# Two heads of a pair on separate row halves of the matmul array in both score products

### What is the reference?

```python
xn = _layernorm(x)                                    # x: (4, 1024, 128), 16 heads of 8
q, k, v = split(xn @ W_qkv + b_qkv)
bias = slopes[:, None, None] * minimum(idx[None, :] - idx[:, None], 0)
scores = einsum('bhtd,bhsd->bhts', q, k) / sqrt(8) + bias
y = einsum('bhts,bhsd->bhtd', softmax(scores), v)
x = x + y @ W_proj + b_proj + ffn(xn)                 # ffn: 8 experts with LoRA, the 2 best gated
```

### What was edited?

The rows of a pair's first head are moved to partitions 0 to 62 of the stages, those of its second head to partitions 64 to 126. The products of one head contract over 51 or 63 of these rows alone, so `k_stage` needs no zeros, loses its axis of heads, and its memset and semaphore go. The two heads' score products are issued next to each other, region by region. The order of the maximum halves changes from one head after the other to the heads in turn, with other instructions of TensorE between most of them. The queries' and the maxima's loads are split by head, so there are nine loads for each unit in place of seven.

```diff
@@ -48,15 +48,16 @@
 QK = NC * D
 MX = 3
 BR = 12
-MAIN = 2 * (QK + MX)
-ALL = MAIN + 2 * BR
+MAIN = QK + MX
+ALL = MAIN + BR
+HB = P // 2
 STEP = 32
 RING = 3
 PROBS = 8
 LAG = 2
 VP = 32
 MAX_LINKS = 5
-LOADS = 7
+LOADS = 9
 HALVES = 2 * NT * 2
 EPS = 1e-5
 SCALE = 1.0 / float(np.sqrt(D))
...
@@ -69,7 +70,8 @@
 
 
 
-FIRST_HALVES = [(v, a, j, h) for v, a in ((0, 0), (0, 1), (1, 0)) for j in range(NT) for h in range(2)]
+FIRST_HALVES = [(v, a, j, h) for v, js in ((0, range(NT)), (1, range(NT // 2))) for j in js for h in range(2)
+                for a in range(2)]
 FFN_STEPS = 3 * (F // P)
 EARLY_HALVES = {CHUNKS - 2: [0] * 6 + [1] * (FFN_STEPS - 6) + [4] + [1] * CT,
                 CHUNKS - 1: [1] * 2 + [2] * (FFN_STEPS - 2) + [4] + [2] * CT}
...
@@ -263,11 +264,6 @@
                     sp.dma_start(wo[:, :, :], w_o).then_inc(s_w, 16)
                     sp.dma_start(iota[:, :, :], iota_in).then_inc(s_w, 16)
 
-                @block.gpsimd
-                def _(pool):
-
-                    nc.gpsimd.memset(k_stage[:, :, :, :, :], 0.0).then_inc(k_blank, 1)
-
                 @block.vector
                 def _(dve):
                     nc.vector.memset(total[:, 0:1], 1.0).then_inc(s_const, 1)
...
@@ -329,22 +325,21 @@
     q_bias, k_bias = q_rows.bitcast(BF16), k_rows.bitcast(BF16)
 
     def products(a):
-        return slice(a * QK, (a + 1) * QK)
+        return slice(a * HB, a * HB + QK)
 
     def most(a):
-        return slice(2 * QK + a * MX, 2 * QK + (a + 1) * MX)
+        return slice(a * HB + QK, a * HB + MAIN)
 
     def bias(a):
-        return slice(MAIN + a * BR, MAIN + (a + 1) * BR)
+        return slice(a * HB + MAIN, a * HB + ALL)
 
     def stage_fixed(sp):
 
-        sp.wait_ge(k_blank, 1)
         for slot in range(RING):
             for a in range(2):
                 sp.dma_start(q_stage[bias(a), slot], q_bias).then_inc(fixed, 16)
                 for form in range(2):
-                    sp.dma_start(k_stage[most(a), slot, a, form], bits[0, 0:MX]).then_inc(fixed, 16)
+                    sp.dma_start(k_stage[most(a), slot, form], bits[0, 0:MX]).then_inc(fixed, 16)
 
     def stage(sp, t, v):
         u, slot = number(t, v), slot_of(v)
...
@@ -352,41 +347,41 @@
         wait(sp, pv_done, (u - RING + 1) * NT)
         sp.dma_start(factor[:, slot],
                      factors[bass.ds(u % PAIRS, 1)].rearrange("o p a t -> (o p) a t")).then_inc(staged[slot], 16)
-        sp.dma_start(q_stage[0:2 * QK, slot],
-                     q_parts[bass.ds(u, 1)].rearrange("o a c d t -> (o a c d) t")).then_inc(staged[slot], 16)
-        sp.dma_start(q_stage[2 * QK:MAIN, slot], bits[1]).then_inc(staged[slot], 16)
         for a in range(2):
+            sp.dma_start(q_stage[products(a), slot],
+                         q_parts[bass.ds(u, 1), a].rearrange("o c d t -> (o c d) t")).then_inc(staged[slot], 16)
+            sp.dma_start(q_stage[most(a), slot], bits[1, 0:MX]).then_inc(staged[slot], 16)
             sp.dma_start(
-                k_stage[products(a), slot, a],
+                k_stage[products(a), slot],
                 k_parts[bass.ds(u, 1), a].rearrange("o c d t -> (o c d) t").unsqueeze(1).to_broadcast(
                     [QK, 2, T])).then_inc(staged[slot], 16)
             sp.dma_start(
-                k_stage[bias(a), slot, a],
+                k_stage[bias(a), slot],
                 k_bias[bass.ds(u % PAIRS, 1), a].rearrange("o r f t -> (o r) f t")).then_inc(staged[slot], 16)
 
     def max_half(pe, t, v, a, j, h, bank):
 
         u, slot = number(t, v), slot_of(v)
-        if j == 0 and a == 0 and h == 0:
+        if j == 0 and h == 0 and a == 0:
             pe.wait_ge(staged[slot], fill(t, v) * (LOADS * 16))
         if isinstance(u, int) and u == 0 and a == 0 and j == 0 and h == 0:
             pe.wait_ge(fixed, 16 * RING * 6)
         for s0, s1, form, rows in regions_by_keys(j, h):
             ins = nc.tensor.matmul(
                 psum[:, bank, s0 - h * 512:s1 - h * 512],
-                q_stage[0:rows, slot, j * P:(j + 1) * P],
-                k_stage[0:rows, slot, a, form, s0:s1], start=True, stop=True)
+                q_stage[a * HB:a * HB + rows, slot, j * P:(j + 1) * P],
+                k_stage[a * HB:a * HB + rows, slot, form, s0:s1], start=True, stop=True)
         ins.then_inc(half_ready, 1)
 
     def first_half(pe, v, a, j, h, bank):
 
-        wait(pe, half_used, v * HALVES + (a * NT + j) * 2 + h - 1)
-        max_half(pe, 0, v, a, j, h, bank + h)
+        wait(pe, half_used, v * HALVES + (j * 2 + h) * 2 + a - 1)
+        max_half(pe, 0, v, a, j, h, bank + a)
 
     def reduce_half(dve, t, v, a, j, h, bank):
 
         u, slot = number(t, v), slot_of(v)
-        dve.wait_ge(half_ready, u * HALVES + (a * NT + j) * 2 + h + 1)
+        dve.wait_ge(half_ready, u * HALVES + (j * 2 + h) * 2 + a + 1)
         nc.vector.tensor_reduce(negmax[:, slot, a, j, h:h + 1], psum[:, bank, :], AX_X, ALU.max,
                                 negate=True).then_inc(half_used, 1)
         if a == 1 and j == NT - 1 and h == 1:
...
@@ -398,7 +393,8 @@
     def stage_maxima(sp, t, v):
         u, slot = number(t, v), slot_of(v)
         wait(sp, mt_copied, u + 1)
-        sp.dma_start(q_stage[2 * QK:MAIN, slot, :], m_rows[:, :]).then_inc(m_staged[slot], 16)
+        for a in range(2):
+            sp.dma_start(q_stage[most(a), slot, :], m_rows[a * MX * NT:(a + 1) * MX * NT, :]).then_inc(m_staged[slot], 16)
 
     def stage_values(pool, t, v):
         u, slot = number(t, v), slot_of(v)
...
@@ -960,10 +956,10 @@
 
         def half_of(t, v, i, k):
 
-            j, h = 2 * (i % CT) + k // 2, k % 2
+            a, h = k % 2, k // 2
             if i < CT:
-                return None if beyond(t, v + 1) else (t, v + 1, 1, j, h)
-            return None if beyond(t, v + 2) else (t, v + 2, 0, j, h)
+                return None if beyond(t, v + 1) else (t, v + 1, a, i + CT, h)
+            return None if beyond(t, v + 2) else (t, v + 2, a, i - CT, h)
 
         def beyond(t, v):
             return isinstance(t, int) and v >= UNITS
...
@@ -1028,21 +1024,20 @@
 
             @block.tensor
             def _(pe):
-                def scores(t, v, i, c, a):
+                def scores(t, v, i, c):
 
                     u, slot = number(t, v), slot_of(v)
                     n = 2 * i + c
-                    if n == 0 and a == 0:
-                        pe.wait_ge(m_staged[slot], fill(t, v) * 16)
-                    if a == 0:
-                        wait(pe, e_ready, u * TILE_STEPS + n - 1)
+                    if n == 0:
+                        pe.wait_ge(m_staged[slot], fill(t, v) * 32)
+                    wait(pe, e_ready, u * TILE_STEPS + n - 1)
                     for t0, t1, form, rows in regions_by_queries(i, c):
-                        ins = nc.tensor.matmul(
-                            psum[:, 2 * c + a, t0 - c * 512:t1 - c * 512],
-                            k_stage[0:rows, slot, a, form, i * P:(i + 1) * P],
-                            q_stage[0:rows, slot, t0:t1], start=True, stop=True)
-                    if a == 1:
-                        ins.then_inc(s_ready, 1)
+                        for a in range(2):
+                            ins = nc.tensor.matmul(
+                                psum[:, 2 * c + a, t0 - c * 512:t1 - c * 512],
+                                k_stage[a * HB:a * HB + rows, slot, form, i * P:(i + 1) * P],
+                                q_stage[a * HB:a * HB + rows, slot, t0:t1], start=True, stop=True)
+                    ins.then_inc(s_ready, 1)
 
                 def weigh(t, v, i):
 
...
@@ -1138,11 +1133,9 @@
                         elif not start:
                             weigh(t, v - 1, NT + i - LAG)
                         max_part(1)
-                        scores(t, v, i, 0, 0)
-                        scores(t, v, i, 0, 1)
+                        scores(t, v, i, 0)
                         max_part(2)
-                        scores(t, v, i, 1, 0)
-                        scores(t, v, i, 1, 1)
+                        scores(t, v, i, 1)
                         max_part(3)
                         if i == Y_STEP and not start:
                             wait_turn(t, v, Y_TURN)
```

More of the change, by code:

```diff
@@ L119, in build @@
         wp = sb("wp", [P, C])
-        k_stage = sb("k_stage", [P, RING, 2, 2, T], BF16)
+        k_stage = sb("k_stage", [P, RING, 2, T], BF16)
         q_stage = sb("q_stage", [P, RING, T], BF16)
@@ L130, in build @@
         psum = ctx.enter_context(nc.psum_tensor("psum", [P, 8, 512], F32))
-        k_blank = sem("k_stage_blank")
         v_zero = sem("v_stage_blank")
@@ L135, in build @@
             nc, sem, sb, psum, k_stage, q_stage, v_stage, factor, negmax, m_min, m_pad, nought, values, ident_b,
-            k_blank, q_parts, k_parts, q_rows, k_rows, const_rows, factors)
+            q_parts, k_parts, q_rows, k_rows, const_rows, factors)
         with ExitStack() as ph:
@@ L310, in unit_steps @@
```

(8 more changed lines are left out.)

### What does the profiler show before the change?

One profiled execution on the slowest core, in us unless ns is written; L12 is line 12 of the kernel. 1 busy time (PEld: TensorE's weight loads), 2 busy tenths in 40 slices (PEclk: granted clock), 3 DMA queues, 4 the chain that ended last, 5 costly groups with the idle time before them and its releaser, 6 DMA issues.

```text
span 984.5 us, 21668 instructions
## 1 busy us (share of the span) xinstructions
PE 936.3 (95%) x6528; PEld 439.1 (45%) x6528; DVE 839.5 (85%) x1493; ACT 607.7 (62%) x798; POOL 334.7 (34%) x583
## 2 busy tenths in 40 slices
PE   2789999889999999999999999999999999999997
PEld 1355565444444444444444444444444444444444
DVE  6998888789899899898998898898898998998932
ACT  3534434216677677676676676676676677776773
POOL 5235534233333333333333333333333333333331
PEclk9889999999999999999999999999999999999999
DMA  5154222100111111111111111111111111111002
GB/s 151 54 139 114 84 65 79 50 16 20 35 39 47 46 43 36 34 34 34 34 34 34 34 34 34 34 34 34 34 35 34 34 34 34 39 45 46 9 23 65
DMA packets 43049, 45.83 MB, mean 47 GB/s; under 512 B 7004, under 2 KB 32348, under 8 KB 43016
## 3 DMA queue, kind: packets, MB, share of 16 engines
q1 hardware_dynamic: 43016, 45.42, 16.3%
HBM read 30.33 MB, written 14.68 MB: 46 GB/s over the span
## 4 chain that ended last, share of the span: by engine, by line
PE 73%; DVE 3%; issue 1%; ACT 0%; DMA 0%; POOLq 0%; POOL 0%; ACTq 0%; DVEq 0%
PE psum L1058 25%; PE psum L375 24%; PE psum L1040 21%; DVE negmax L390 3%; PE psum L1089 1%; PE psum L1116 1%; PE psum L1103 0%; ACT probs L1191 0%; DMA q_stage<-m_rows 0%; POOLq L996 0%; POOL probs L1020 0%; DVE acc L1223 0%; ACT y_cols L1174 0%; ACT turned L1204 0%; ACT y_turned L1180 0%
## 5 line engine op out<-in xcount | busy, mean ns | idle before, releaser
L390 DVE TENSOR_REDUCE negmax<-psum 128x1 f32<-128x512 f32 x1024 | 669.3, 688 | 79.3 <-PE psum L375 74.9
L1191 ACT ACTIVATE probs<-psum 128x1024 f32<-128x1024 f32 x512 | 496.3, 1021 | 227.9 <-PE psum L1040 226.2
L375 PE MATMUL psum<-k_stage,q_stage 126*128 126x128 bf16 (+7 forms) x1792 | 364.2, 290 | 11.4 <-DVE negmax L390 5.8
L1020 POOL TENSOR_TENSOR probs<-probs,factor 128x256 f32<-128x256 f32 x256 | 187.0, 731 | 509.1 <-ACT probs L1191 509.1
L1040 PE MATMUL psum<-q_stage,k_stage 126*128 126x128 bf16 (+7 forms) x1792 | 306.8, 288 | 0.4 <-DMA q_stage<-m_rows 0.4
L375 PEld LDWEIGHTS psum<-k_stage,q_stage 126*128 126x128 bf16 (+1 forms) x1792 | 151.9, 97 | 305.5 <-DVE negmax L390 230.1
L1058 PE MATMUL psum<-probs,v_stage 128*32 128x512 f32 x2048 | 272.7, 604 | 1.8 <-POOL probs L1020 1.8
L1040 PEld LDWEIGHTS psum<-q_stage,k_stage 126*128 126x128 bf16 (+1 forms) x1792 | 150.9, 98 | 69.5 <-ACT probs L1191 8.8
L560 POOL TENSOR_TENSOR hid<-relu 128x512 f32<-128x512 f32 x32 | 42.5, 1344 | 95.1 <-ACT relu L720 95.1
L716 ACT ACTIVATE relu<-psum,bcol 128x512 f32<-128x512 f32 x32 | 21.9, 686 | 80.0 <-PE psum L639 80.0
L1058 PEld LDWEIGHTS psum<-probs,v_stage 128*32 128x32 f32 x2048 | 40.4, 108 | 66.6 <-issue 57.0
(11 more groups left out here) (95 smaller groups left out, 494.4 us busy)
## 6 DMA issues: line engine op xcount, KB each, us to landing
k_stage<-k_parts SPq DMA_DIRECT2D x64, 192.0 KB
q_parts<-parts SPq DMA_DIRECT2D x48, 128.0 KB, 2.3
k_parts<-parts SPq DMA_DIRECT2D x48, 128.0 KB, 2.3
q_stage<-q_parts SPq DMA_DIRECT2D x32, 192.0 KB
factor<-in_factors SPq DMA_DIRECT2D x32, 128.0 KB
k_stage<-in_k_rows SPq DMA_DIRECT2D x64, 48.0 KB
acc<-in_x SPq DMA_DIRECT2D x4, 512.0 KB, 5.8
out<-acc SPq DMA_DIRECT2D x8, 256.0 KB, 2.3
```

Of the source, the lines that this page charges most:

```text
L375: ins = nc.tensor.matmul(psum[:, bank, s0 - h * 512:s1 - h * 512], q_stage[0:rows, slot, j * P:(j + 1) * P], k_stage[0:rows, slot, a, form ...
L390: nc.vector.tensor_reduce(negmax[:, slot, a, j, h:h + 1], psum[:, bank, :], AX_X, ALU.max, negate=True).then_inc(half_used, 1)
L1020: nc.gpsimd.tensor_tensor(tile, tile, factor[:, slot], ALU.mult).then_inc(d_ready, 1)
L1191: nc.scalar.activation(probs[:, n % PROBS], psum[:, 2 * c:2 * c + 2, :], ACT.Exp).then_inc(e_ready, 1)
```

### How fast was the old version?

| | |
|---|---|
| measured, median of 3 | 986.38 us |
| profiled execution, first to last instruction (span) | 984.5 us |
| TensorE matmul busy | 936.3 us (95%) |
| VectorE busy | 839.5 us (85%) |
| ScalarE busy | 607.7 us (62%) |
| GpSimd busy | 334.7 us (34%) |
| TensorE on the chain that ended last | 73% |
| mean granted TensorE clock | 0.989 of full speed |

### What did the forecast say?

The prediction took TensorE as the limit before the change, with VectorE close behind, and VectorE's 2.60 us as the step after it. Sum: 986.4 - 60 - 4, about 922 us; range 905 to 948 us.

### Did it help?

Faster: a run takes 5.3% less time than it did.

The changed kernel takes 932.61 us (median of four, 930.04 to 935.51) against 986.28 us for the kernel before; the ratio is 0.947, 95% interval 0.944 to 0.950. The profiled execution took 930.04 us, with a span of 928.2 us.

A forecast was written before the change was run, and what follows sets the result against it.

The forecast's parts named there:

- TensorE was the limit before: Attention stage: TensorE fills each 2.85 us key step; VectorE needs 2.60 us and idles 0.25 us.
- TensorE would need 2.45 us for a step: Attention key step: side-by-side score products halve each pair's 0.43 us, saving TensorE two times about 0.2 us.
- VectorE then sets the step: Attention key step after the change: VectorE's four maxima, 2.60 us, become the limit.
- 60 us for the steady part: Gain kept from VectorE's 74.9 us idle before maxima that TensorE ends; some idle time stays.
- 4 us at the start: Start: without GpSimd's 10.34 us blanking, VectorE's 5.19 us mean shortens; 4 of 5 us counted, since weights must land.
- The other side: Attention stage: halves do not overlap and switching drains the array, 51 us more, about 1,034 us; slower by over 0.3%: 0.04.

### Why was the prediction right, and which terms were mis-sized?

**Main cause.** The kernel became 53.7 us faster because the products of the two heads run side by side on separate rows of the array. With each product put back on all rows (and the zeros and their blanking with them), and the new order of the instructions and the nine loads kept, the kernel took 985.47 us, a ratio of 1.000 to the kernel before (0.999 to 1.002). With the row halves it took 932.61 us. The ordinary key step fell from 2.85 to 2.49 us. A product on half of the rows did not get quicker, 0.21 us for 512 columns in both; the gain is that two run at a time. Under Key Properties the Trainium skill's page "TensorEngine Tiling (Array Packing)" says that different tiles can load weights and multiply in parallel; the trace agrees, with two maximum halves and both score pairs in 0.68 us in place of 1.32 us.

**TensorE was the limit before: right.** The prediction read that TensorE fills the step. With VectorE's maxima cut to half of their columns the kernel before fell by only 1.4%, to 972.07 us, and its ordinary step stayed at 2.86 us. Of these 14 us 8.8 lie in the first stage and its way into the second.

**TensorE would need 2.45 us for a step: too cautious.** With the maxima cut in the changed kernel the ordinary step is 2.22 us, so TensorE needs no more. The prediction halved only the time of the score pairs. The single maximum halves also overlap, since a half on the upper rows is followed by a score product on the lower ones.

**VectorE then sets the step: right; at 2.60 us: mis-sized.** Cutting the maxima to half of their columns in the changed kernel brought 32.7 us (932.61 to 899.95 us, 7.4 of them ahead of the second unit's row minima) and took the ordinary step from 2.49 to 2.22 us. But the 2.60 us that the prediction read as VectorE's need for four maxima holds waits for TensorE that do not show as gaps. With half the columns in each maximum, the kernel before still started two of a step's four about 0.66 us behind the one ahead, so TensorE spaced them. In the changed kernel four maxima behind an idle stretch took 2.48 us, and 19 in a row 11.83 us, 0.62 us each, or 2.49 us for four, the ordinary step. The prediction took VectorE's idle time for the whole gain that VectorE can have. Of that idle time, 74.9 us before, only 15.9 us went (59.0 us are left); 31 us came from the busy time of the same maxima (669.3 to 638.0 us).

**60 us for the steady part: a little too much, and near by luck in part.** The prediction kept 60 us of VectorE's 74.9 us of idle time. The steady part can be read between the row minima of the second and of the last unit (first two lines the kernel before, last two the changed one; timelines of VectorE):

```profile
231.24 0.27 DVE L395 TENSOR_TENSOR m_min<-negmax 128x16 f32<-128x16 f32 x1
938.48 0.28 DVE L395 TENSOR_TENSOR m_min<-negmax 128x16 f32<-128x16 f32 x1
```

```profile
230.43 0.18 DVE L390 TENSOR_TENSOR m_min<-negmax 128x16 f32<-128x16 f32 x1
884.53 0.17 DVE L390 TENSOR_TENSOR m_min<-negmax 128x16 f32<-128x16 f32 x1
```

That is 707.2 us against 654.1 us: 53.1 us for 30 units, from 23.6 to 21.8 us each. The units' tail gives another 2.4 us (984.5 - 938.48 against 928.2 - 884.53). Two errors stand against each other here. The step fell further than VectorE's 2.60 us would allow: at 0.36 us for each of eight steps, 30 units would have won 86 us. But only five of a unit's eight steps fell so far, on average over 28 units. The step that also turns the outputs fell from 3.30 to 3.10 us and the one that also turns the maxima from 3.15 to 3.09 us; why so little was not tried. And the step that meets the loads grew from 2.85 to 3.20 us. Missing from the sum was this new wait: a unit's first maximum half needs its loads, which are issued one after the other once the previous unit's buffers are free, and with shorter steps that moment comes before they have landed. With the factor's load moved behind the eight that TensorE needs, the kernel took 922.11 us, 10.5 us less, and the step in which the wait falls went from 3.20 to 2.78 us on average. With nine loads and the long steps of the products on all rows that step was 2.85 us, so the two more loads alone cause no wait; seven loads with the short steps were not tried.

**4 us at the start: right in mechanism, but given back.** The prediction counted 4 us for a small mean on VectorE that no longer waits while GpSimd blanks the key stage. With the blanking of the key stage gone, VectorE's mean takes 0.17 us in place of 5.19 us, and by the first values from the matmuls the changed kernel is 3.9 us ahead. Of this 1.7 us is left at the row minima of the first unit, and 0.8 us at those of the second (231.24 against 230.43 us). Two losses show; how much of the 3.1 us each took was not tried. In the first stage, where maximum halves stand between fp32 products, one group of eight fp32 products and a half takes longer; before, and after:

```profile
185.94 1.05 PE L661 MATMUL psum<-wo,hid 128*128 128x128 f32 x8
186.83 0.39 PE L375 MATMUL psum<-k_stage,q_stage 126*128 126x128 bf16 x3
187.05 1.05 PE L661 MATMUL psum<-wo,hid 128*128 128x128 f32 x8
```

```profile
182.36 1.16 PE L657 MATMUL psum<-wo,hid 128*128 128x128 f32 x8
183.45 0.39 PE L370 MATMUL psum<-k_stage,q_stage 51*128 51x512 bf16 x1
183.77 1.16 PE L657 MATMUL psum<-wo,hid 128*128 128x128 f32 x8
```

That is 1.11 us before and 1.41 us after, 0.30 us more with the half on half of the rows. With all rows put back the groups at this place took 1.11 to 1.16 us. And at the entry into the second stage, in 216 to 226 us, the granted clock averages 0.55 of full speed in the changed kernel, that is mostly its lower level of 1.2 GHz, and 0.83 with all rows put back. TensorE had stood idle just before for about the same time (3.28 us in the changed kernel, 3.41 us with all rows put back), so why the lower level lasts longer stays open.

**The other side.** The prediction feared that switching between full and half rows costs more than it brings. A cost shows, 0.30 us for a half on half of the rows between fp32 products on all of them. In the second stage every step goes between score products on half rows and weighings on all rows, and the ordinary step still fell by 0.36 us.

So 922 us was missed by 10.6 us. In the profiled executions the start and its way into the second stage brought 0.8 us and not 4, and the steady part with the tail 55.5 us and not 60. The other 2.6 us are that the profiled execution of the changed kernel, 930.04 us, was faster than the median of its four, 932.61 us. That the kernel with the factor's load moved took 922.11 us does not confirm the sum, which had no term for that wait.

### What carries over to other kernels?

Where products contract over few enough rows for half of the array (51 and 63 here), put independent ones on separate halves and next to each other in TensorE's order; neighbours of another kind overlap too when they alternate the halves. Then price the engine behind TensorE by its pace when it is really fed, since rows that look back to back can be paced by the producer (four maxima took 2.60 us so, and 2.48 us when fed), and look for the transfers that were on time only because the step was long.

### What did the runs show of the hardware?

- Two products on the lower and the upper 64 rows, each with weights of its own, ran side by side: a maximum half and a score product of the other head started at 604.54 and 604.55 us, and two halves with two score pairs took 0.68 us in place of 1.32 us. On the same rows, 512 columns took 0.21 us on half of them and on all of them.
- Eight fp32 products on all rows and one bf16 half between two such groups took 1.11 us with the half contracting over all rows, and 1.41 us with it on half of them. The Trainium skill's page "TensorEngine Tiling (Array Packing)", under Key Properties, says that changing the tiling mode drains TensorE; the 0.30 us more agree with it.
- While GpSimd blanked a tile in SBUF for 10.34 us, a VectorE operation on 128x8 elements took 5.19 us, to the end of that memset, and 0.17 us without it. The Trainium skill's page "SBUF — State Buffer", under "SBUF: two separate sides", tells of a port pair of the two engines that one holds for a whole instruction; the trace agrees.
- VectorE's maximum over 128x512 fp32 in PSUM has a mean duration of 683 ns in the profile, but 19 in a row took 11.83 us, 0.62 us each: the durations of neighbours overlap.
